# A recurrent layer whose key rows are split over the two partitions of a head

## The diff under test

The weights are arranged so that the second lane of a head has its 16 features rotated by 8. Each lane's first 8 features (`OWN`) are then the other lane's last 8. Products, squares, scaled keys and elimination cover the first 8 only. The sums use `I + swap` in place of the identity and so add both lanes. After the elimination TensorE moves the other lane's 8 rows over (a matmul with `swap`), and ScalarE copies them into `kappa`. The key products come earlier in VectorE's order, the second half of the keys later in TensorE's and ScalarE's, and one more weight of 128 KB is loaded.

```diff
-LATE_LOADS = 9
+LATE_LOADS = 10
+OWN = HD // 2
...
@@ scalar
                 nc.scalar.activation(k_ch[:, 1024 * i:1024 * (i + 1)], lanes, ACT.Copy).then_inc(key_lanes_copied, 1)
-                nc.scalar.activation(squares[:, 1024 * i:1024 * (i + 1)], lanes, ACT.Square).then_inc(key_squared, 1)
+                if i == 0:
+                    nc.scalar.activation(squares[:, 0:1024], lanes, ACT.Square).then_inc(key_squared, 1)
...
             nc.scalar.activation(ln_one_plus[:, :, :], one_plus_exp[:, :, :], ACT.Ln).then_inc(gate_logs, 1)
-            take_keys(1)
...
             nc.scalar.activation(T["vp_rroot"][:, :], T["ln_vp_arg"][:, :], ACT.Exp, scale=-0.5)\
                 .then_inc(decays_done, 1)
+            take_keys(1)
...
             root_of_norm(T["query_rroot"][:, :], T["ln_query"][:, :], T["query_sumsq"][:, :]).then_inc(rq_done, 1)
+            for a in range(2):
+                act.wait_ge(lanes_summed, 3 + a)
+                nc.scalar.activation(kappa[:, OWN * S + BLK * a:OWN * S + BLK * (a + 1)], SB[0][:, a, :], ACT.Copy)\
+                    .then_inc(key_lanes_copied, 1)
...
@@ vector
+            dve.wait_ge(key_lanes_copied, 1)
+            own = key_chunks[:, 0:OWN]
+            V.tensor_tensor(gram_products_first, own[:, :, :, 1:4],
+                            own[:, :, :, 0:1].to_broadcast([P, OWN, NC, 3]), ALU.mult).then_inc(gram_products, 1)
+            V.tensor_tensor(gram_products_late[:, :, :, 0:2], own[:, :, :, 2:4],
+                            own[:, :, :, 1:2].to_broadcast([P, OWN, NC, 2]), ALU.mult).then_inc(gram_products, 1)
+            V.tensor_tensor(gram_products_late[:, :, :, 2:3], own[:, :, :, 3:4], own[:, :, :, 2:3],
+                            ALU.mult).then_inc(gram_products, 1)
...
-            dve.wait_ge(key_lanes_copied, 2)
-            V.tensor_tensor(gram_products_first, key_chunks[:, :, :, 1:4],
-                            key_chunks[:, :, :, 0:1].to_broadcast([P, HD, NC, 3]), ALU.mult).then_inc(gram_products, 1)
...
-            V.tensor_tensor(gram_products_late[:, :, :, 0:2], key_chunks[:, :, :, 2:4],
-                            key_chunks[:, :, :, 1:2].to_broadcast([P, HD, NC, 2]), ALU.mult).then_inc(gram_products, 1)
-            V.tensor_tensor(gram_products_late[:, :, :, 2:3], key_chunks[:, :, :, 3:4], key_chunks[:, :, :, 2:3],
-                            ALU.mult).then_inc(gram_products, 1)
...
-            a = run(V.tensor_tensor(kap_t[:, 0:HD, :], by_t(k_ch), wide(bcoef, HD, C), ALU.mult))
+            a = run(V.tensor_tensor(kap_t[:, 0:OWN, :], by_t(k_ch)[:, 0:OWN, :], wide(bcoef, OWN, C), ALU.mult))
...
-            eliminate(0, HD)
+            eliminate(0, OWN)
+            dve.nop().then_inc(kap_eliminated, 1)
...
+            dve.wait_ge(key_lanes_copied, 2)
             dve.wait_ge(bank_set, 3)
...
             eliminate(HD, HD + 1)
+            dve.wait_ge(key_lanes_copied, 4)
...
@@ tensor
+            both_lanes, other_lane = lane_mix_sb[:, 0, :], lane_mix_sb[:, 1, :]
+            pe.wait_ge(gram_products, 3)
+            first, late = (v[:, 0:OWN * NC * 3].rearrange("p (d x) -> p d x", d=OWN) for v in (spare, pair_tmp))
+            for g, products in enumerate((first, late)):
+                for d in range(OWN):
+                    last = MM(SA[0][:, 3 * NC * g:3 * NC * (g + 1)], both_lanes, products[:, d, :], start=(d == 0),
+                              stop=(d == OWN - 1), skip_group_check=True)
+            last.then_inc(grams_summed, 1)
+            pe.wait_ge(key_squared, 1)
+            pe.wait_ge(gates_sigmoid, 2)
+            for d in range(OWN):
+                last = MM(SA[1][:, 0:S], both_lanes, squares[:, S * d:S * (d + 1)], start=(d == 0), stop=(d == OWN - 1))
+            last.then_inc(lanes_summed, 1)
             keys_to_lanes(1)
-            pe.wait_ge(key_squared, 2)
-            pe.wait_ge(gates_sigmoid, 2)
...
             for d in range(HD):
+                if d == OWN:
+                    pe.wait_ge(key_lanes_copied, 2)
...
+            pe.wait_ge(kap_eliminated, 1)
+            pe.wait_ge(query_lanes_copied, 1)
+            for a in range(2):
+                MM(SB[0][:, a, :], other_lane, kappa[:, BLK * a:BLK * (a + 1)], start=True, stop=True)\
+                    .then_inc(lanes_summed, 1)
...
@@ host
+    own_first = lambda w, axis: np.concatenate([w, np.roll(w, -OWN, axis=axis)], axis=-1)
+    lane_swap = np.kron(np.eye(NB, dtype=f32), np.kron(np.array([[0.0, 1.0], [1.0, 0.0]], f32), np.eye(H, dtype=f32)))
+        "lane_mix": np.stack([np.eye(P, dtype=f32) + lane_swap, lane_swap], axis=1),
```

More of the change, by code:

```diff
@@ L67, with perceiver_kernel @@
 NVEC = len(VEC)
-def perceiver_kernel(nc, x, ctx_t, mask, wq, wk, wv, wo, vec, rows, ident, avg, w_xz, w_key, w_val, w_gate, w_qry,
+def perceiver_kernel(nc, x, ctx_t, mask, wq, wk, wv, wo, vec, rows, ident, avg, lane_mix, w_xz, w_key, w_val, w_gate, w_qry,
                      lane_bias, key_bias, key_rows, w_read, w_out, ffn_w, ffn_at, ffn_b, out):
@@ L93, in perceiver_kernel @@
         avg_sb = sb("avg_sb", [P, P])
+        lane_mix_sb = sb("lane_mix_sb", [P, 2, P])
         wq_sb, wk_sb, wv_sb, wo_sb = (sb(n, [P, DM]) for n in ("wq_sb", "wk_sb", "wv_sb", "wo_sb"))
@@ L390, in perceiver_kernel @@
         masked_counted = sem("masked_counted")
+        kap_eliminated = sem("kap_eliminated")
         flag_done = sem("flag_done")
@@ L415, in perceiver_kernel @@
         pool_retrieved = sem("pool_retrieved")
-        norms_summed = sem("norms_summed")
+        lanes_summed = sem("lanes_summed")
         g_masked = sem("g_masked")
@@ L449, in perceiver_kernel @@
         query_chunks = chunked(q_ch, C)
-        gram_products_late = pair_tmp[:, 0:HD * NC * 3].rearrange("p (d c j) -> p d c j", d=HD, j=3)
+        gram_products_late = pair_tmp[:, 0:OWN * NC * 3].rearrange("p (d c j) -> p d c j", d=OWN, j=3)
         inner_c = chunked(inner, C)
@@ L568, in _ @@
                              (ffn_w_sb[:, :], ffn_w), (ffn_at_sb[:, :], ffn_at), (ffn_b_sb[:, :], ffn_b),
-                             (avg_sb[:, :], avg)):
+                             (avg_sb[:, :], avg), (lane_mix_sb[:, :, :], lane_mix)):
                 sp.dma_start(dst, src).then_inc(late_weights_loaded, 16)
@@ L974, in _ @@
                 .then_inc(decays_done, 1)
-            act.wait_ge(norms_summed, 1)
+            act.wait_ge(lanes_summed, 1)
             root_of_norm(T["key_rroot"][:, :], T["ln_key"][:, :], SA[1][:, 0:S]).then_inc(kroot_done, 1)
@@ L982, in _ @@
                 .then_inc(decays_done, 1)
+            take_keys(1)
             for i in range(2):
                 act.wait_ge(query_lanes_done, i + 1)
[L985 to L989, removed]
+                lanes = SB[i][:, :, :].rearrange("p a x -> p (a x)")
+                nc.scalar.activation(q_ch[:, 1024 * i:1024 * (i + 1)], lanes, ACT.Copy).then_inc(query_lanes_copied, 1)
+                if i == 0:
+                    nc.scalar.activation(squares[:, 0:1024], lanes, ACT.Square).then_inc(query_squared, 1)
+            act.wait_ge(lanes_summed, 2)
             nc.scalar.activation(T["query_sumsq"][:, :], SA[1][:, S:2 * S], ACT.Copy).then_inc(norm_copied, 1)
@@ L1334, in tt @@
                 return run(V.tensor_tensor(o, x0, x1_, op))
-            gram_products_first = spare[:, 0:HD * NC * 3].rearrange("p (d c j) -> p d c j", d=HD, j=3)
+            gram_products_first = spare[:, 0:OWN * NC * 3].rearrange("p (d c j) -> p d c j", d=OWN, j=3)
             gram_of = SA[0][:, 0:NPAIR * NC].rearrange("p (g c j) -> p g c j", g=2, j=3)
             coupling_of = dcoef.rearrange("p (g c j) -> p g c j", g=2, j=3)
+            dve.wait_ge(key_lanes_copied, 1)
[6 more added lines that the diff above has]
+                            ALU.mult).then_inc(gram_products, 1)
             dve.wait_ge(gate_exps, 2)
@@ L2019, in _ @@
                     last.then_inc(query_lanes_done, 1)
-            pe.wait_ge(query_squared, 2)
+            pe.wait_ge(query_squared, 1)
             pe.wait_ge(key_norm_taken, 1)
[L2023 to L2026, removed]
+            for d in range(OWN):
+                last = MM(SA[1][:, S:2 * S], both_lanes, squares[:, S * d:S * (d + 1)], start=(d == 0),
+                          stop=(d == OWN - 1), skip_group_check=True)
+            last.then_inc(lanes_summed, 1)
             pe.wait_ge(phasors_done, 3)
@@ L2061, in _ @@
             last.then_inc(ffn_done, 1)
-INPUTS = ["x", "ctx_t", "mask", "wq", "wk", "wv", "wo", "vec", "rows", "ident", "avg", "w_xz", "w_key", "w_val",
+INPUTS = ["x", "ctx_t", "mask", "wq", "wk", "wv", "wo", "vec", "rows", "ident", "avg", "lane_mix", "w_xz", "w_key", "w_val",
           "w_gate", "w_qry", "lane_bias", "key_bias", "key_rows", "w_read", "w_out", "ffn_w", "ffn_at", "ffn_b"]
@@ L2116 @@
     lane_bias = np.zeros((HD, 3, NB, 2, H), f32)
-    lane_bias[:, 0] = b_in[2 * DI:3 * DI].reshape(H, HD).T[:, None, None, :]
+    for s in range(2):
```

(6 more changed lines are left out.)

## What the kernel has to compute

```python
Q = (x_conv @ Q_w).reshape(b, l, h, hd)
K = K / (jnp.linalg.norm(K, axis=-1, keepdims=True) + 1e-06)
Q = Q / (jnp.linalg.norm(Q, axis=-1, keepdims=True) + 1e-06)
Vg = V * vp_scale[..., None]
def step(S, inp):
    ct, st, kt, vt, bt = inp
    S0, S1 = (S[:, :, 0], S[:, :, 1])
    Sd = jnp.stack([ct[..., None] * S0 + st[..., None] * S1, -st[..., None] * S0 + ct[..., None] * S1], axis=2)
    pred = jnp.einsum('bhsd,bhd->bhs', Sd, kt)
    Sn = Sd + bt[:, :, None, None] * (vt - pred)[..., None] * kt[:, :, None, :]
    return (Sn, Sn)
...
retrieved = jnp.einsum('blhsd,blhd->blhs', Y, Q) * sel_C_gate[..., None]
```

## Baseline

| | us |
|---|---|
| median of 3 executions | 261.44 |
| lowest, highest | 260.41, 262.0 |
| the profiled execution: own time | 261.98 |
| the profiled execution: span | 259.9 |

### One profiled run, no edit

The page is one execution under the profiler, slowest core; times in us unless marked ns, Lnnn a source line. Parts: engine busy times, 40 slices in busy tenths (PEclk is TensorE's granted clock), DMA queues, the critical chain, the costliest instruction groups (busy, mean ns, idle before and its releaser), DMA issues.

```text
span 259.9 us, 5044 instructions
## 1 busy us (share of the span) xinstructions
PE 155.3 (60%) x1937; PEld 92.6 (36%) x1937; DVE 169.2 (65%) x516; ACT 89.0 (34%) x139; POOL 83.4 (32%) x169
## 2 busy tenths in 40 slices
PE   7789799478999999639967189882000000013333
PEld 2434344223454455323657089780000000012322
DVE  4767755055467711068819982999888888995561
ACT  2464777231256675543573400411600000000400
POOL 5575992020221120000102387007317657800000
PEclk9999999855599999965897759978555555555575
DMA  5811015520100007200000000000000000000001
GB/s 150 299 45 26 24 34 68 72 35 1 45 2 3 3 4 226 78 6 0 5 3 0 0 0 3 5 0 0 0 1 0 0 0 0 0 1 0 0 0 40
DMA packets 8346, 7.67 MB, mean 30 GB/s; under 512 B 1360, under 2 KB 7424, under 8 KB 8320
## 3 DMA queue, kind: packets, MB, share of 16 engines
q1 hardware_dynamic: 8032, 7.24, 11.3%
q10 hardware_dynamic: 288, 0.08, 0.1%
HBM read 4.85 MB, written 0.26 MB: 20 GB/s over the span
## 4 chain that ended last, share of the span: by engine, by line
PE 46%; DVE 36%; ACT 7%; issue 7%; DMA 2%; SPq 0%; DVEq 0%
PE SB L1737 7%; PE OT L1757 6%; PE SA L1666 5%; DVE dot_terms L1500 4%; PE SA L2011 4%; PE SB L1734 4%; DVE terms L1506 4%; DVE k_stack L1463 3%; DVE k_stack L1510 3%; DVE k_stack L1504 3%; DVE k_stack L1467 2%; DMA ctx_sb<-in_ctx_t 2%; PE SB L1607 2%; PE MI L1607 2%; PE SA L2050 1%
## 5 line engine op out<-in xcount | busy, mean ns | idle before, releaser
L1087 DVE CUSTOM_DVE_ANT_0 junk<-SA,mask_neg 128x512 bf16<-128x512 f32 x58 | 37.8, 689 | 32.6 <-PE SA L1666 32.4
L855 ACT ACTIVATE probs<-SB 128x1024 f32<-128x1024 f32 x32 | 32.8, 1025 | 32.4 <-PE SB L1737 32.4
L2038 PE MATMUL SB<-probs,w_rd 32*128 32x128 f32 x16 | 1.5, 456 | 55.7 <-DVE probs L1525 55.7
L1757 PE MATMUL OT<-probs,v_ones 128*9 128x128 f32 x512 | 21.7, 291 | 0.6 <-ACT probs L855 0.6
L1737 PE MATMUL SB<-neg_id,mask_bf 128*128 128x512 bf16 x64 | 21.5, 421 | 0.0
L2038 PEld LDWEIGHTS SB<-probs,w_rd 32*128 32x128 f32 x16 | 1.1, 316 | 56.5 <-DVE probs L1525 56.5
L903 ACT ACTIVATE gn_ln<-gn_var_eps 128x8 f32<-128x8 f32 x1 | 0.2, 209 | 53.1 <-DVE gn_var_eps L1546 53.1
L1666 PE MATMUL SA<-k_stack,q_stack 48*128 48x512 bf16 x58 | 15.3, 439 | 2.6 <-DVE head_maxima L1087 2.5
L1734 PE MATMUL SB<-q_stack,k_stack 51*128 51x128 bf16 x256 | 13.6, 229 | 3.1 <-issue 3.0
L627 POOL TENSOR_SCALAR no_key<-head_maxima 128x8 f32<-128x8 f32 x6 | 1.5, 250 | 42.9 <-DVE head_maxima L1087 42.8
L1757 PEld LDWEIGHTS OT<-probs,v_ones 128*9 128x9 f32 x512 | 11.2, 93 | 9.5 <-issue 6.5
(11 more groups left out here) (359 smaller groups left out, 389.3 us busy)
## 6 DMA issues: line engine op xcount, KB each, us to landing
k_stack<-k_split SPq DMA_DIRECT2D x24, 64.0 KB
mask_sb<-in_mask SPq DMA_DIRECT2D x1, 768.0 KB, 6.5
ctx_sb<-in_ctx_t SPq DMA_DIRECT2D x1, 768.0 KB, 7.6
q_stack<-q_split SPq DMA_DIRECT2D x12, 48.0 KB
k_f<-in_w_qry SPq DMA_DIRECT2D x1, 512.0 KB, 3.8
x_sb<-in_x SPq DMA_DIRECT2D x1, 256.0 KB, 3.2
ctx_sb<-in_ctx_t SPq DMA_DIRECT2D x1, 256.0 KB, 4.9
mask_sb<-in_mask SPq DMA_DIRECT2D x1, 256.0 KB, 5.0
```

What stands on the lines that cost most here:

```text
L855: nc.scalar.activation(probs[:, n % 3, :, :], SB[n % 2][:, :, :].rearrange("p a (c s) -> p (a c) s", c=4), ACT.Exp, scale=SCALE).then_inc( ...
L1087: nc.vector.tensor_tensor_reduce(junk[:, n % 2, :], score_bank(PAIRS * b + p, e), mask_neg[:, b, :], 1.0, -3.0e38, ALU.add, ALU.max, head_ ...
L1757: last = MM(OT[32 * j:32 * j + DH + 1, S * g:S * (g + 1)], v_ones[:, b, t, h, :], probs[:, (n - 1) % 3, 4 * e + i, :], start=(t == 0 and g ...
```

## Expected

From about 147 us to the walk, VectorE was taken to bound the kernel, with one long wait for TensorE. Savings of 14.6 us less about 4 us given back net 10.6 us: 250.8 us, range 246.8 to 255.0.

## Measured

New time over old: 0.948, so faster.

| | before | changed |
|---|---|---|
| median, us | 261.5 | 247.38 |
| lowest, highest, us | 260.41, 262.0 | 246.82, 249.67 |
| profiled execution, own time and span, us | 261.98, 259.9 | 247.04, 244.9 |

The ratio of the times is 0.948, with a 95% interval of 0.941 to 0.955: the changed kernel is faster.

A forecast was written before the change was run, and what follows sets the result against it.

The forecast's parts named there:

- The two late products: Two late key products on VectorE, from 147.90 to about 150.1 us, move into an idle stretch: 2.2 us saved.
- The wait of 5.64 us for the sums: VectorE's wait for TensorE's product sums goes, with half as many sums starting some 18 us earlier: 5.6 us saved.
- Half of the scaling and elimination: VectorE's key scaling and elimination, 160.60 to 174.89 us, covers half the feature rows: about 6.8 us saved.
- The exchange of rows is hidden: Two matmuls and two copies run while VectorE does the value scale and the bank, so they should cost nothing.
- About 4 us given back by the rotations: GpSimd's rotations start later and are delayed beside VectorE's long operations, ending near 169.5 us; VectorE asks near 165.6.
- The way to a slower kernel: Nearly all 28 GpSimd operations delayed 0.7 us each, walk 4 us later, 265 us; slower by over 1% given 0.02.

## Afterwards

### Why the prediction was right, and where its terms were off

The time was forecast at 250.8 us with a range of 246.8 to 255.0, and 247.38 us was measured. The main cause of the gain is that VectorE's path from the first gate operation to the walk became 12.40 us shorter (49.95 to 37.55 us; 37.58 in a second profile). It lost a wait of 5.64 us for sums on TensorE, two products of 2.2 us, and 5.4 us of elimination. What it won beside these (1.8 us of shorter operations away from GpSimd) and what it gave back (2.6 us) nearly cancel. Point by point:

- **The two late products, 2.2 us.** Right. They run where VectorE would be idle, at 127.07 to 128.3 us. With them put back at half size, 1.3 us returned. The third, earlier product was not counted, also rightly: its 1.75 us became a wait for ScalarE.
- **The wait of 5.64 us for the sums.** Right that it went: the instruction has no wait in the changed kernel. The prediction gave two reasons, half as many sums and a start some 18 us earlier. With the number of matmuls doubled at the early place the stretch changed by 0.10 us, so the early place suffices by itself. With half the sums at the old place, in a kernel whose rotations also come first, the wait was 1.60 us, so the smaller number alone would have taken most of it too. The two reasons overlap and must not be added.
- **Half of the scaling and elimination, 6.8 us.** This term was too large. It measured 5.38 us between the two traces (14.29 to 8.91 us). With scaling and elimination put back over all 16 rows the stretch grew by 5.65 us, and by 5.58 us where the rotations also came first. The operations did not halve: one of 512 elements took 1.10 us before, one of 256 took 0.61 us, so that by these two 0.12 us of each does not shrink (an estimate). Those beside GpSimd took up to 0.73 us, and the hand-over to the exchange added a pause of 0.2 us.
- **The exchange of rows is hidden.** Right. TensorE and ScalarE had finished it at 159.9 us, and VectorE's first step of the walk, which needs it, came at 169.83 us.
- **About 4 us given back by the rotations.** The new wait is 2.62 us. The forecast had GpSimd's rotations start 4 us later and last 4 us longer beside VectorE's long operations. Counted from the first gate operation they started 2.8 us later (14.94 us behind it, 12.18 before) and lasted 3.8 us longer (18.38 us, 14.54 before). So the lengthening was right and the late start too large. When VectorE asks for them was forecast well, 30.9 us behind the first gate operation against 30.7 measured, but by luck: the elimination saved 1.4 us less than forecast, and operations ahead of it 1.8 us more.
- **What the wait is worth.** The forecast took the wait for time lost by the late start of the rotations. Starting them earlier did not win it back. With the rotations ahead of the copy they ended 5.6 us sooner and the wait was gone, but VectorE's operations became 2.69 us longer and the stretch stayed at 37.62 us. With the full elimination both orders took 43.20 us. Of the 2.69 us, 0.77 fell on one operation beside the moved copy, so the runs do not show what the rotations alone would have won.
- **What was left out.** GpSimd's copy and rotations moved away from VectorE's gate chain. One operation there fell from 1.19 to 0.35 us, and some 0.9 us more came off others up to the sums (9.62 us were saved there: 5.64, 2.2 and 0.84 by rows, the rest is what remains); one of these fell from 0.56 to 0.22 us. With the rotations moved ahead again, it took 0.56 us again and 0.7 us of the 0.9 came back. This made up for the elimination term.
- **The way to a slower kernel.** With the rotations ending near 185 us, as it has it, the walk would start 4.9 us later than before and not 4, since 4.55 us lie between the value row and the walk. The rotations ended at 165.6 us.

So the terms of the changed stretch are 9.62 us up to the sums, 5.38 us of elimination, and 2.60 us given back from there to the walk: 12.40 us, against the 10.6 us forecast. The other 1.7 us of the 14.1 us between the medians lie outside it. The walk and what follows took 75.22 and 75.07 us. A repeated comparison put the medians 11.4 us apart (259.86 and 248.44), so that the two comparisons lie on both sides of the 12.40 us. The attention, whose code is the same but for one more weight load of 128 KB, ended at 109.01 to 110.90 us in seven profiles of kernels with the change and at 112.00 us in the only one of the kernel before. Scatter of this size can explain the 1.7 us; whether a part of them is the change's own stays open.

The Trainium skill, page "SBUF — State Buffer", section "SBUF: two separate sides", calls the port pair of VectorE and GpSimd "an exclusive lock, not a bandwidth split", held for the whole instruction, also where VectorE reads two inputs from SBUF and GpSimd reads there too. The trace agrees: a GpSimd subtraction of 0.33 us that began inside a VectorE operation took 1.19 us and ended 0.18 us after it, and a VectorE product of 0.29 us that began inside a GpSimd copy took 1.06 us and ended 0.12 us after it.

### What to carry to other kernels

Work that lies ahead of a wait can be made smaller or be started earlier; if either alone suffices, count the gain once, and take the move that also keeps it in an idle stretch. Where VectorE and GpSimd run side by side on SBUF, do not count a wait for GpSimd as time to be won (here an edit that removed 2.62 us of it won nothing): before moving GpSimd's work, look at what VectorE runs at the new place, and sum the lengthening of both. When parts of a kernel outside the change scatter by more than the effect, cut the trace at instructions that both kernels have; here the stretch repeated within 0.1 us in two profiles where whole executions differed by up to 7.6 us.

### What was not expected of the hardware

- A GpSimd subtraction of 64 elements took 0.33 us beside short VectorE operations, 1.19 us when it met one of 1024 elements (1.34 us) and 2.26 us when it met one of 2048 (2.41 us). In both cases that is what was left of the VectorE operation (1.01 and 2.07 us) and 0.2 us more.
- 32 matmuls of 96 columns took 3.81 us at a granted clock of 1.00 and 6.33 us at 0.58, behind 11.85 us of rest. The Trainium skill, page "TensorE: Matmul & The Clock Gate", section "What's actually happening", says that "activity releases the throttle"; the trace agrees: the early sums follow other matmuls directly and ran at 1.00.
